# Choosing row blocks by predicated copies inside PSUM, and moving row hats between VectorE and ScalarE, in a deformable-convolution block

## The chip, the cores and the metric

The kernel runs on the 8 cores of one Trainium2 chip. Each core computes one of the 8 images of the batch, with the same program and no exchange between cores. The time is device microseconds of the slowest core; lower is better.

## What is computed

`x` has shape (8, 64, 16, 16). A channel norm is followed by a deformable 3x3 convolution, and then by a sparse mixture of experts on the tokens. Cut to what matters here:

```python
off  = conv2d(x, w_off, b_off)                 # (B, G=8, KK=9, 2, H, W): where each tap reads
attn = softmax(conv2d(x, w_attn, b_attn))      # over the 9 taps, for each group
samp = bilinear_sample(xg, base_y + off_y, base_x + off_x)   # 8 channels for each group, tap and pixel
x    = x + einsum('bgnkhw,bgkhw,ognk->bohw', samp, attn, w_out) + b_out
t    = _ln_t(tokens(x));  t = tokens(x) + top2_experts(t, w1, w2, w3)
```

A bilinear sample is a sum over rows r and columns c of `hat(y - r) * hat(x - c) * image[r, c]`, with `hat(d) = max(0, 1 - |d|)`.

## The kernel before, in words

A core holds one image of 256 tokens (pixels) as `TILES` = 2 tiles of 128 partitions. For each tile there are 9 taps x 8 groups = 72 samples (`SAMPLES`) for each token.

The 16 image rows are covered by 5 windows (`WINS`) of 4 rows (`ROWS`), each 3 rows (`STEP`) after the one before. `beyond` holds for each sample four flags: does its row lie at or past row 3, 6, 9, 12? Their sum `wcount` is the window, `trow` the position in that window. `hrow` becomes the row hats, in the steps of `ROWS_OF`: beyond, count, trow, drow (distance to each of the 4 rows), arow (its absolute value), hrow (1 minus it, cut at 0). The samples go through this in three chunks: `a` is taps 0 and 1 of tile 0 (64 values a partition), `b` is taps 2 to 8 of tile 0 (224 values), `c` is all of tile 1 (288 values). `row_weights(piece)` on VectorE (L527) multiplies row hats by attention shares. The column hats are made in the same way in `hcol` by parts of a tile (`COL_PARTS`): `col_distances(j, part)` on GpSimd (L364), then `abs_columns` (L860) and `hat_columns` (L868) on ScalarE.

A unit is one tap of one tile: 18 units, worked in 9 groups n of two. For each group:

- `build(n)` (L289) multiplies row weights by column hats into `wgt`, 1024 values a partition; VectorE does groups 0 and 1, GpSimd groups 2 to 8. It waits for `s_wrow` and `s_hcol`.
- TensorE transposes it into PSUM (L1010 for groups 0 and 1, `split_transposes` L1023 for the others).
- ScalarE copies it to `wgt_t` (`evacuate` L833, `evacuate_group` L826). `split_transposes(n + 1)` waits until the evacuation of group n is done, since it writes the same banks.
- `window_products(n)` (L1042) multiplies by the image windows `win` into two PSUM banks, each of 8 slots of 8 channels x 5 windows. Two pairs of banks alternate, so from group 2 on it waits for the pick of group n - 2.
- `pick(n)` takes the window that each sample lies in. Window 0 is copied to `samp` (VectorE L577 for groups 0 to 3, ScalarE L816 for the others), and then four predicated copies on VectorE (L594) overwrite it by windows 1 to 4 where the flag is set.

TensorE's order is written out: `split_transposes(n + 1)`, `window_products(n)`. After group 5 come the transposes of tile 0's samples, after group 8 `y_transpose(0)` (L1081), the gate's logits (L1087), and then the experts (`hidden` L1105, `expert_out` L1120). Every engine runs its calls in the order of the text, with semaphores between engines. The orders on VectorE, ScalarE and GpSimd are plain lists of such calls. Two lines of GpSimd's stood so:

```python
            col_distances(0, 1)
            row_distances(POOL_CHUNK)      # drow of chunk b
            col_distances(0, 2)
            col_distances(1, 0)
            col_distances(1, 1)
            build(2)
```

Of the kernel before, what the change touches and what calls it, by code (L numbers as in the profile page):

```python
# [61 lines left out]
POOL_CHUNK = "b"  # L62
# [5 lines left out]
VECTOR_BASES = 4  # L68
# [30 lines left out]
def block_kernel(nc, x_tokens, w_pos, w_xl, positions, small, w_out, gate, gate_bias, w1, w2, w3, out):  # L99
    with ExitStack() as ctx:  # L100
# [45 lines left out]
        trow_b = sb("trow_b", [P, SAMPLES - 2 * G])  # L146
# [94 lines left out]
        s_base = sem("s_base")  # L241
        s_base_first = sem("s_base_first")
# [10 lines left out]
        s_pick = sem("s_pick")  # L253
        s_st = sem("s_st")
# [76 lines left out]
        def _(pool):  # L331
# [41 lines left out]
            def first_shares():  # L373

                pool.wait_ge(s_pick, WINS - 1)
# [17 lines left out]
            def row_distances(c):  # L393

                j, lo, hi = CHUNKS[c]
                shape = [P, hi - lo, ROWS]
                pool.wait_ge(s_rows[c], ROWS_OF["trow"])
                nc.gpsimd.tensor_tensor(hrow[:, j, lo:hi], trow_b[:].unsqueeze(2).broadcast_to(shape),
                                        row_no.unsqueeze(1).broadcast_to(shape), ALU.subtract).then_inc(s_rows[c], 1)
# [3 lines left out]
            row_distances(POOL_CHUNK)  # L403
            col_distances(0, 2)
            col_distances(1, 0)
            col_distances(1, 1)
            build(2)
            build(3)
            build(4)
            col_distances(1, 2)  # L410
            build(5)
# [44 lines left out]
        def _(dve):  # L456
# [31 lines left out]
            def rows(c, step):  # L488
# [14 lines left out]
                if step == "trow":  # L503
                    dve.wait_ge(done, ROWS_OF["count"])
                    if c == POOL_CHUNK:
                        trow = trow_b[:]
# [7 lines left out]
            def row_weights(piece):  # L514
# [9 lines left out]
                else:  # L524
# [3 lines left out]
                    row_factors(first, last), hrow[:, j, lo:hi], 1.0,  # L528
# [43 lines left out]
            def first_window(n):  # L572

                dve.wait_ge(s_mm, 2 * n + 2)
                bank = MM_BANK + 2 * (n % 2)
                slots = banks[:, bank:bank + 2, :].rearrange("p u (g x) -> p (u g) x", x=SLOT)
                nc.vector.tensor_copy(samp[:, 2 * n:2 * n + 2].rearrange("p u g c -> p (u g) c"),  # L577
                                      slots[:, :, 0:CW].rearrange("p s (c v) -> p s c v", v=WINS)[:, :, :, 0]
                                      ).then_inc(s_base_first, 1)

            def pick(n):

                if n < VECTOR_BASES:
                    dve.wait_ge(s_base_first, n + 1)
                else:
                    dve.wait_ge(s_base, n + 1 - VECTOR_BASES)
                bank = MM_BANK + 2 * (n % 2)
                slots = banks[:, bank:bank + 2, :].rearrange("p u (g x) -> p (u g) x", x=SLOT)
                from_window = slots[:, :, 0:CW].rearrange("p s (c v) -> p s c v", v=WINS)
                past = beyond[:].rearrange("p j s v -> p (j s) v").bitcast(U32)  # L590
                for v in range(1, WINS):
                    if v > 1:
                        dve.wait_ge(s_pick, (WINS - 1) * n + v - 1)
                    nc.vector.copy_predicated(  # L594
                        samp[:, 2 * n:2 * n + 2].rearrange("p u g c -> p (u g) c"),
                        past[:, 2 * G * n:2 * G * (n + 1), v - 1].unsqueeze(2).broadcast_to([P, 2 * G, CG]),
                        from_window[:, :, :, v]).then_inc(s_pick, 1)
# [62 lines left out]
            for step in ("beyond", "count", "trow", "drow"):  # L660
                rows("a", step)
            rows("b", "beyond")
            first_columns()
            soft(0, "amax")
            rows("b", "count")
            soft(0, "ash")
            rows("b", "trow")
# [3 lines left out]
            for step in ("asum", "arec", "ashare"):  # L671
                soft(0, step)
# [4 lines left out]
            rows("c", "beyond")  # L677
            soft(1, "ash")
            for step in ("count", "trow"):
                rows("c", step)  # L680
            soft(1, "asum")
            rows("c", "drow")
            soft(1, "arec")
            first_window(0)
            soft(1, "ashare")
            row_weights(3)
            pick(0)
            for n in range(1, VECTOR_BASES):
                first_window(n)
                pick(n)  # L690
            pick(4)
            pick(5)
            pick(6)
# [89 lines left out]
        def _(act):  # L783
# [17 lines left out]
            def row_weights(c):  # L801
# [4 lines left out]
                nc.scalar.activation(hrow[:, j, lo:hi], hrow[:, j, lo:hi], ACT.Abs).then_inc(done, 1)  # L806
                act.wait_ge(done, ROWS_OF["arow"])
# [3 lines left out]
            def first_window(n):  # L811

                act.wait_ge(s_mm, 2 * n + 2)
                bank = MM_BANK + 2 * (n % 2)
                slots = banks[:, bank:bank + 2, :].rearrange("p u (g x) -> p (u g) x", x=SLOT)
                nc.scalar.activation(samp[:, 2 * n:2 * n + 2].rearrange("p u g c -> p (u g) c"),  # L816
                                     slots[:, :, 0:CW].rearrange("p s (c v) -> p s c v", v=WINS)[:, :, :, 0],
# [398 lines left out]
```

## Time and profile before

| | |
|---|---|
| time, median of 3 runs | 56.84 us (56.71 to 56.92) |
| the profiled execution's own time | 56.91 us |
| its span, slowest core (core 3) | 55.0 us (cores 54.2 to 55.0) |
| busy: PE, DVE, ACT, POOL | 47.4, 39.5, 29.8, 28.9 us |
| chain that ended last, by engine | PE 54%, DVE 18%, ACT 17% |

The profile is of one execution. All times below are from the start of the span of core 3. PE is TensorE, DVE VectorE, ACT ScalarE, POOL GpSimd. In a timeline a row gives the start, the busy time and the call, and in brackets how long the engine had been idle and what released it. Instructions with no wait between them overlap by some 0.1 us at their ends.

### The profile page before, as it was taken

Reading aid. Unit: us, or ns where it says so; the run is one execution under the profiler, and the core shown is the slowest. Engines: PE = TensorE matmul, PEld = TensorE weight load, DVE = VectorE, ACT = ScalarE, POOL = GpSimd, SP = SyncE. Lnnn points to the kernel's source line nnn. Section 1 sums busy time; section 2 is a strip of 40 time slices with the busy share of each in tenths; the row PEclk is TensorE's granted clock in tenths of the full one; section 3 lists DMA queues with packets and bytes.
Section 4 is the critical chain, followed back from the end, with each engine's and each line's share of the span. In section 5 each row is a group of like instructions: output and inputs, shape, how many; then the busy total and the mean of one; then the engine's idle time right before and its main releaser. Section 6 shows DMA issues by size and latency. Waiting matters only on the chain.

```text
span 55.0 us, 2156 instructions; the slowest of 8 cores (54.2 to 55.0 us)
## 1 busy us (share of the span) xinstructions
PE 47.4 (86%) x864; PEld 40.2 (73%) x864; DVE 39.5 (72%) x145; ACT 29.8 (54%) x66; POOL 28.9 (52%) x44
## 2 busy tenths in 40 slices
PE   2999699998881989999999999699999999999500
PEld 1674499986661968988979988597788989878300
DVE  3743669795897597975844585868979689979750
ACT  0350406799959939998669282987231442142200
POOL 4308600979899199999996003021030771387400
PEclk9999999999999999999999999999999999999985
DMA  0595277999920000000000000000000000001001
GB/s 0 128 108 148 84 107 214 232 190 182 313 50 0 12 0 0 0 0 12 0 0 18 0 0 0 0 12 0 0 0 6 0 12 0 0 0 34 1 0 24
DMA packets 1554, 2.60 MB, mean 47 GB/s; under 512 B 772, under 2 KB 1160, under 8 KB 1416
## 3 DMA queue, kind: packets, MB, share of 16 engines
q1 hardware_dynamic: 1248, 2.07, 17.0%
q10 hardware_dynamic: 296, 0.39, 4.6%
q8 instruction: 7, 0.11, 0.9%
q14 instruction: 3, 0.02, 0.2%
HBM read 2.39 MB, written 0.07 MB: 45 GB/s over the span
## 4 chain that ended last, share of the span: by engine, by line
PE 54%; DVE 18%; ACT 17%; issue 5%; POOL 1%; DVEq 0%
PE banks L1105 15%; PE banks L1042 11%; PE banks L945 8%; PE banks L1023 6%; PE banks L1120 6%; DVE samp L594 5%; ACT silu L929 3%; ACT wgt_t L833 3%; ACT hcol L868 3%; DVE wgt L289 2%; ACT hcol L860 2%; ACT wgt_t L826 2%; PE banks L972 2%; DVE partial L738 1%; PE banks L1075 1%
## 5 line engine op out<-in xcount | busy, mean ns | idle before, releaser
L289 POOL TENSOR_TENSOR wgt<-wrow,hcol 128x1024 f32<-128x1024 f32 x7 | 13.4, 1937 | 1.4 <-DVE wrow L527 1.3
L594 DVE COPY_PREDICATED samp<-beyond,banks 128x128 f32<-128x128 uint32 x36 | 10.8, 303 | 3.6 <-ACT samp L816 2.6
L1042 PE MATMUL banks<-win,wgt_t 128*64 128x80 f32 x288 | 12.2, 236 | 0.4 <-ACT wgt_t L833 0.3
L1042 PEld LDWEIGHTS banks<-win,wgt_t 128*64 128x64 f32 x288 | 10.6, 137 | 1.4 <-issue 0.5
L929 ACT ACTIVATE silu<-banks 128x512 f32<-128x512 f32 (+1 forms) x9 | 4.9, 550 | 9.1 <-PE banks L1105 8.3
L1105 PE MATMUL banks<-y_ch,w12s 64*128 64x128 f32 x128 | 9.4, 284 | 0.1
L826 ACT ACTIVATE wgt_t<-banks 128x512 f32<-128x512 f32 x14 | 7.6, 593 | 2.3 <-PE banks L1023 2.3
L1105 PEld LDWEIGHTS banks<-y_ch,w12s 64*128 64x128 f32 x128 | 7.9, 187 | 0.6 <-issue 0.2
L945 PE MATMUL banks<-warm 128*128 128x256 bf16 x30 | 6.0, 371 | 1.1 <-DVE warm L457 1.1
L707 DVE TENSOR_TENSOR hid<-silu,banks 128x512 f32<-128x512 f32 (+1 forms) x9 | 5.6, 626 | 1.6 <-ACT silu L929 1.5
L1023 PE MATMUL banks<-ident,wgt 64*128 64x64 f32 x112 | 5.0, 227 | 1.6 <-ACT wgt_t L833 1.4
L1120 PE MATMUL banks<-w3s,hid 128*64 128x64 f32 x128 | 5.7, 229 | 0.6 <-DVE hid L707 0.6
L364 POOL TENSOR_TENSOR hcol<-px,cst 128x384 f32<-128x384 f32 (+1 forms) x5 | 4.4, 884 | 3.5 <-DVE px L566 3.2
L1023 PEld LDWEIGHTS banks<-ident,wgt 64*128 64x128 f32 x112 | 4.2, 139 | 2.6 <-issue 2.1
L1120 PEld LDWEIGHTS banks<-w3s,hid 128*64 128x64 f32 x128 | 4.5, 137 | 2.0 <-DVE hid L707 1.4
L945 PEld LDWEIGHTS banks<-warm 128*128 128x128 bf16 x30 | 3.8, 132 | 2.4 <-DVE warm L457 1.1
L423 POOL TENSOR_TENSOR total<-total,scaled 128x256 f32<-128x256 f32 x4 | 2.9, 726 | 4.0 <-DVE disp L657 2.0
L385 POOL TENSOR_TENSOR rstd<-var_eps,minus_half 128x1 f32<-128x1 f32 x2 | 1.1, 550 | 6.6 <-DVE var_eps L614 6.6
L860 ACT ACTIVATE hcol<-hcol 128x384 f32<-128x384 f32 (+2 forms) x6 | 3.1, 522 | 0.2 <-DVE hcol L564 0.2
L868 ACT ACTIVATE hcol<-hcol 128x384 f32<-128x384 f32 (+2 forms) x6 | 3.1, 516 | 0.1
L289 DVE TENSOR_TENSOR wgt<-banks,hcol 128x512 f32<-128x512 f32 (+1 forms) x3 | 2.5, 866 | 0.8 <-ACT hcol L868 0.6
L391 POOL TENSOR_TENSOR gexp<-euler,gdif 128x1 f32<-128x1 f32 x2 | 1.1, 548 | 3.4 <-DVE gdif L637 3.4
(110 smaller groups left out, 68.6 us busy)
## 6 DMA issues: line engine op xcount, KB each, us to landing
w12s<-in_w SPq DMA_DIRECT2D x2, 512.0 KB, 6.5
w3s<-in_w SPq DMA_DIRECT2D x1, 512.0 KB, 9.2
wxl<-in_w_xl ACTq DMA_DIRECT2D x1, 360.0 KB, 4.7
wp<-in_w_pos SPq DMA_DIRECT2D x1, 180.0 KB, 3.7
wo<-in_w_out SPq DMA_DIRECT2D x1, 160.0 KB, 7.2
x_tok<-in_x SPq DMA_DIRECT2D x1, 64.0 KB, 2.8
out_tokens<-result SPq DMA_DIRECT2D x2, 32.0 KB, 2.7
cst<-in_small ACTq DMA_DIRECT2D x1, 20.0 KB, 3.0
```

Of the source, the lines that this page charges most:

```text
L289: return eng.tensor_tensor(wgt[n % WGT_BUFS][:, lo:hi], row_factors(units[0], units[-1] + 1).unsqueeze(3).broadcast_to(shape), hcol[:, s, ...
L364: nc.gpsimd.tensor_tensor(hcol[:, SAMPLES * j + lo:SAMPLES * j + hi, :], px[:, j, lo:hi].unsqueeze(2).broadcast_to(shape), col_no.unsqueez ...
L594: nc.vector.copy_predicated(samp[:, 2 * n:2 * n + 2].rearrange("p u g c -> p (u g) c"), past[:, 2 * G * n:2 * G * (n + 1), v - 1].unsqueez ...
L707: nc.vector.tensor_tensor(hid[q % 2][:, 0:width], silu[q % 2][:, 0:width], banks[:, H2_BANK + q % 2, 0:width], ALU.mult).then_inc(s_hid, 1)
L826: nc.scalar.activation(wgt_t[:, first:first + 2, :, tokens], banks[:, TR_BANK + h, :] .rearrange("p (u a t) -> p u a t", u=2, a=PAIRS), AC ...
L868: nc.scalar.activation(cols, cols, ACT.Relu, bias=1.0, scale=-1.0).then_inc(s_hcol, 1)
L929: nc.scalar.activation(silu[q % 2][:, 0:width], banks[:, H1_BANK + q % 2, 0:width], ACT.Silu).then_inc(s_silu, 1)
L945: nc.tensor.matmul(banks[:, MM_BANK, 0:2 * P], warm[:, 0:P], warm[:, 0:2 * P], start=True, stop=True)
L1023: last = nc.tensor.transpose(banks[:, TR_BANK + h, col:col + C], wgt[n % WGT_BUFS][tokens, g:g + 2] .rearrange("p g r w -> p (g r w)"), id ...
L1042: last = nc.tensor.matmul(slots[half, :, 0:CW], wgt_t[:, u % EVAC_BUFS, a, half], win[:, a], start=True, stop=True)
L1105: last = nc.tensor.matmul(banks[:, bank + q % 2, P * i:P * (i + 1)], w12[rows, first + i, :], y_ch[rows, j], start=True, stop=True)
L1120: last = nc.tensor.matmul(banks[half, EO_BANK + q % 2, C * i:C * (i + 1)], hid[q % 2][:, tokens], w3s[:, first + i, :], start=True, stop=True)
```

## The change

**Pick.** For each group one predicated copy writes windows 1 and 3 over windows 0 and 2 inside PSUM (256 elements, flags 0 and 2), a second one writes window 4 over window 2 (flag 3), a plain copy moves window 0 to `samp`, and a third predicated copy writes window 2 over it (flag 1). ScalarE's and VectorE's `first_window` are gone.

**Row hats.** Chunk a's arow and hrow go from ScalarE to VectorE, as does chunk c's hrow. Chunk b's drow goes from GpSimd to VectorE, with `trow` in PSUM. ScalarE makes chunk b's two steps right after the first column hats.

**Orders.** VectorE, ScalarE and GpSimd get new orders. On GpSimd `col_distances(1, 1)` comes behind `build(3)`, and `build(5)` ahead of `col_distances(1, 2)`.

```diff
+                if step == "arow":
+                    dve.wait_ge(done, ROWS_OF["drow"])
+                    nc.vector.scalar_tensor_tensor(hrow[:, j, lo:hi], hrow[:, j, lo:hi], -1.0, hrow[:, j, lo:hi],
+                                                   ALU.mult, ALU.max).then_inc(done, 1)
+                if step == "hrow":
+                    dve.wait_ge(done, ROWS_OF["arow"])
+                    nc.vector.tensor_scalar(hrow[:, j, lo:hi], hrow[:, j, lo:hi], 1.0, 1.0, ALU.min,
+                                            ALU.subtract).then_inc(done, 1)
...
-                    row_factors(first, last), hrow[:, j, lo:hi], 1.0,
+                    row_factors(first, last), hrow[:, j, lo:hi], -1.0 if c in "ac" else 1.0,
...
+                of = slots[:, :, 0:CW].rearrange("p s (c v) -> p s c v", v=WINS)
+                picked = samp[:, 2 * n:2 * n + 2].rearrange("p u g c -> p (u g) c")
+                ours = slice(2 * G * n, 2 * G * (n + 1))
+                dve.wait_ge(s_mm, 2 * n + 2)
+                nc.vector.copy_predicated(of[:, :, :, 0:4:2],
+                                          past[:, ours, 0:3:2].unsqueeze(2).broadcast_to([P, 2 * G, CG, 2]),
+                                          of[:, :, :, 1:4:2]).then_inc(s_pairs, 1)
+                dve.wait_ge(s_pairs, n + 1)
+                nc.vector.copy_predicated(of[:, :, :, 2], past[:, ours, 3].unsqueeze(2).broadcast_to([P, 2 * G, CG]),
+                                          of[:, :, :, 4]).then_inc(s_upper, 1)
+                nc.vector.tensor_copy(picked, of[:, :, :, 0]).then_inc(s_lower, 1)
+                dve.wait_ge(s_upper, n + 1)
+                dve.wait_ge(s_lower, n + 1)
+                nc.vector.copy_predicated(picked, past[:, ours, 1].unsqueeze(2).broadcast_to([P, 2 * G, CG]),
+                                          of[:, :, :, 2]).then_inc(s_pick, 1)
```

The orders after the change:

```
VectorE: rows a beyond; b beyond; a count; b count; a trow; b trow; first_columns; b drow; soft(0) amax;
         a drow; soft(0) ash; a arow; a hrow; row_weights(0); build(0) in two; soft(0) asum; c beyond;
         soft(0) arec, ashare; row_weights(1), (2); build(1); soft(1) amax; c count; soft(1) ash; c trow;
         c drow; soft(1) asum, arec, ashare; c hrow; row_weights(3); pick(0) to pick(6); x1 ... y; pick(7), (8)
ScalarE: abs_columns(0,0); exponentials(0); hat_columns(0,0); row_weights(b); abs_columns(0,1);
         copy_centres; hat_columns(0,1); copy_windows; evacuate(0), (1); abs_columns(0,2); hat_columns(0,2);
         exponentials(1); evacuate(2), (3); row_weights(c), arow alone; abs_columns(1,0); hat_columns(1,0);
         then by group as before, without first_window
GpSimd:  col_distances(0,1), (0,2), (1,0); build(2), (3); col_distances(1,1); build(4), (5);
         col_distances(1,2); build(6); first_shares; build(7), (8)
```

## Rows read from the trace of the kernel before

**Rows 1.** Windows of core 3: length, busy time by engine (count), PEclk, DMA share, GB/s.
```profile
20.00:28.00 8.00, 7.97 (x194) 7.21 (x195) 5.76 (x20) 6.46 (x14) 8.00 (x7) 1.00 0.01 2
39.00:48.00 9.00, 9.00 (x167) 7.91 (x165) 7.81 (x29) 2.56 (x5) 3.23 (x6) 1.00 0.01 3
```

**Rows 2.** The chain that ended last, where the group loop begins: start, length, what.
```profile
19.93 0.71 PE banks L1023 x16
```

**Rows 3.** Timeline of TensorE: transposes of groups 2 and 6, then the first hidden layers.
```profile
17.74 0.71 PE L1023 MATMUL banks<-ident,wgt 64*128 64x64 f32 x16 [1.39 <-ACT wgt_t L833]
...
25.87 0.72 PE L1023 MATMUL banks<-ident,wgt 64*128 64x64 f32 x16
...
35.37 2.06 PE L1105 MATMUL banks<-y_ch,w12s 64*128 64x128 f32 x32
```

**Rows 4.** Timeline of ScalarE, from the first exponentials to the last column hats.
```profile
10.02 0.23 ACT L799 ACTIVATE banks<-ash 128x72 f32<-128x72 f32 x1 [0.29 <-DVE ash L543]
...
13.74 0.59 ACT L833 ACTIVATE wgt_t<-banks 128x512 f32<-128x512 f32 x1
...
15.95 0.60 ACT L833 ACTIVATE wgt_t<-banks 128x512 f32<-128x512 f32 x1 [0.65 <-PE banks L1010]
...
17.48 0.44 ACT L806 ACTIVATE hrow<-hrow 128x288 f32<-128x288 f32 x1
...
18.72 1.06 ACT L826 ACTIVATE wgt_t<-banks 128x512 f32<-128x512 f32 x2
...
23.63 0.53 ACT L860 ACTIVATE hcol<-hcol 128x384 f32<-128x384 f32 x1
```

**Rows 5.** Timeline of VectorE, from the first softmax to the last two picks.
```profile
9.76 0.22 DVE L543 TENSOR_TENSOR ash<-banks,amax 128x72 f32<-128x72 f32 x1
...
10.69 1.29 DVE L289 TENSOR_TENSOR wgt<-banks,hcol 128x512 f32<-128x512 f32 x2
...
12.39 0.24 DVE L556 TENSOR_TENSOR banks<-banks,arec 128x72 f32<-128x72 f32 x1
12.88 0.23 DVE L527 SCALAR_TENSOR_TENSOR banks<-hrow,banks 128x64 f32<-128x64 f32 x1 [0.24 <-ACT hrow L808]
...
15.26 0.45 DVE L498 TENSOR_TENSOR beyond<-banks,cst 128x288 f32<-128x288 f32 x1
...
18.43 0.46 DVE L527 SCALAR_TENSOR_TENSOR wrow<-hrow,banks 128x288 f32<-128x288 f32 x1 [0.72 <-ACT hrow L808]
...
33.81 2.50 DVE L594 COPY_PREDICATED samp<-beyond,banks 128x128 f32<-128x128 uint32 x8
```

**Rows 6.** Timeline of GpSimd, from the first column distances to the last.
```profile
9.56 1.06 POOL L364 TENSOR_TENSOR hcol<-px,cst 128x512 f32<-128x512 f32 x1 [3.17 <-DVE px L566]
...
14.01 3.81 POOL L289 TENSOR_TENSOR wgt<-wrow,hcol 128x1024 f32<-128x1024 f32 x2 [0.16 <-ACT hcol L868]
19.11 1.93 POOL L289 TENSOR_TENSOR wgt<-wrow,hcol 128x1024 f32<-128x1024 f32 x1 [1.28 <-DVE wrow L527]
21.00 0.84 POOL L364 TENSOR_TENSOR hcol<-px,cst 128x384 f32<-128x384 f32 x1
```

**Rows 7.** The copies of the picks by line: ns min/median/max, first and last start.
```profile
L594 DVE COPY_PREDICATED samp<-beyond,banks x36: 293/303/313, 18.8 to 36.0; 128x128 f32<-128x128 uint32 x36
...
L577 DVE COPY samp<-banks x4: 239/287/293, 17.3 to 23.9; 128x128 f32<-128x128 f32 x4
```

**Rows 8.** VectorE operations on SBUF alone, with GpSimd's beside them (timeline, then by line).
```profile
44.23 0.72 POOL L423 TENSOR_TENSOR total<-total,scaled 128x256 f32<-128x256 f32 x1 [0.31 <-DVE scaled L720]
...
L637 DVE TENSOR_TENSOR gdif<-top x2: 158/325/492, 36.6 to 44.5; 128x1 f32<-128x1 f32 x2
...
L653 DVE TENSOR_SCALAR hotp<-cst,top_nof,gp x4: 286/289/290, 38.6 to 47.0; 128x16 f32<-128x16 f32 x4
...
L473 DVE TENSOR_SCALAR xn<-x_tok,moments,rstd x2: 341/344/346, 5.1 to 5.4; 128x128 f32<-128x128 f32 x2
...
L355 POOL TENSOR_SCALAR_AFFINE_SELECT sel<-sel x6: 231/236/325, 5.1 to 6.2; 128x64 f32<-128x64 f32 x6
```

More of the change, by code:

```diff
@@ L391, in gate_exp @@
                 nc.gpsimd.tensor_tensor(gexp[:, j], euler[:], gdif[:, j], ALU.pow).then_inc(s_gexp, 1)
[L393 to L399, printed above, removed]
             pool.wait_ge(s_cst, 16)
             col_distances(0, 1)
-            row_distances(POOL_CHUNK)
             col_distances(0, 2)
             col_distances(1, 0)
-            col_distances(1, 1)
             build(2)
             build(3)
+            col_distances(1, 1)
             build(4)
+            build(5)
             col_distances(1, 2)
-            build(5)
             build(6)
@@ L570, in build, with pick @@
                 build_weights(nc.vector, n, units).then_inc(s_wgt[n], 1)
[L572 to L574 removed]
+            past = beyond[:].rearrange("p j s v -> p (j s) v").bitcast(U32)
+            def pick(n):
                 bank = MM_BANK + 2 * (n % 2)
                 slots = banks[:, bank:bank + 2, :].rearrange("p u (g x) -> p (u g) x", x=SLOT)
[L577 to L579 removed]
@@ L581, in pick @@
[L581 to L597, printed above, removed]
+                of = slots[:, :, 0:CW].rearrange("p s (c v) -> p s c v", v=WINS)
@@ L659, in _ @@
             route_steps = list(ROUTE.value)
-            for step in ("beyond", "count", "trow", "drow"):
-                rows("a", step)
+            rows("a", "beyond")
             rows("b", "beyond")
+            rows("a", "count")
+            rows("b", "count")
+            rows("a", "trow")
+            rows("b", "trow")
             first_columns()
+            rows("b", "drow")
             soft(0, "amax")
-            rows("b", "count")
+            rows("a", "drow")
             soft(0, "ash")
-            rows("b", "trow")
+            rows("a", "arow")
+            rows("a", "hrow")
             row_weights(0)
@@ L670, in _ @@
             build(0, (1,))
-            for step in ("asum", "arec", "ashare"):
-                soft(0, step)
+            soft(0, "asum")
+            rows("c", "beyond")
+            soft(0, "arec")
+            soft(0, "ashare")
             row_weights(1)
@@ L676, in _ @@
             soft(1, "amax")
-            rows("c", "beyond")
+            rows("c", "count")
             soft(1, "ash")
-            for step in ("count", "trow"):
-                rows("c", step)
+            rows("c", "trow")
+            rows("c", "drow")
             soft(1, "asum")
-            rows("c", "drow")
             soft(1, "arec")
-            first_window(0)
             soft(1, "ashare")
+            rows("c", "hrow")
             row_weights(3)
             pick(0)
-            for n in range(1, VECTOR_BASES):
-                first_window(n)
+            for n in range(1, 7):
                 pick(n)
-            pick(4)
-            pick(5)
-            pick(6)
             for step in ("x1", "stats", "moments", "eps", "y"):
@@ L910, in _ @@
                         evacuate_group(n + 1)
-                if n >= VECTOR_BASES:
-                    first_window(n)
                 if n in (2, 3):
```

40 lines of the change are left out of this document (15 added, 25 removed).

## The prediction, made blind

> **What bounds the kernel now.** I read the windows first. From 20 to 28 us TensorE is busy 7.97 of 8.00 us, and from 39 to 48 us 9.00 of 9.00, at the full granted clock [rows 1]. So from the third group on a faster engine elsewhere gives nothing by itself; what counts is when TensorE's loop starts, and whether it has to stop later. The chain of waits tells what starts it: TensorE's transposes of group 3 at 19.93 [rows 2], behind ScalarE's two evacuations of group 2, which end at 19.78 [rows 4]. The three groups from there to 25.87 [rows 3] take 1.98 us each. VectorE was busy 5.76 of the same 8 us [rows 1], so the picks are not what TensorE waits for.
>
> The timelines say what is close to becoming a wait. ScalarE is a nearly unbroken queue from its first exponentials (10.02) to the evacuation of group 2 (18.72 to 19.78), with one idle stretch of 0.65 us ahead of 15.95 [rows 4]. GpSimd is busy for all of 20 to 28 us [rows 1]. Its last `col_distances` ended at 21.84 [rows 6], and ScalarE reached the Abs that needs it only at 23.63 [rows 4]: 1.8 us of slack. Behind that Abs stand the Relu and the evacuation of group 5, and behind those TensorE's transposes of group 6, at 25.87 [rows 3], with no slack of TensorE's own.
>
> **The picks.** Before: a copy of 0.29 us and four predicated copies of 0.30 [rows 7], one behind the other, 1.65 us with the gaps of 0.03. After: one of 256 elements, one of 128, a plain copy, one of 128. The trace has no predicated copy of 256 elements and none that writes PSUM. Lower bound 0.30 (as for 128), upper 0.61 (two of them); I take 0.44, the 128 further elements at 1.04 ns, which is VectorE's pace between 72 elements (`ash`, 0.22 us) and 288 (chunk c's `beyond`, 0.45 us) [rows 5]. The pick is then 0.44 + 0.30 + 0.29 + 0.30 less one overlap of 0.09, plus waits, 1.30 us: 0.35 us shorter. Its worth is nothing: the cover is TensorE's 1.98 us a group, and only a pick of over 1.98 us would break it. Nor does the end gain. Pick 7, the first half of the 2.50 us that start at 33.81 [rows 5], was done at 35.1, and hidden(0) came at 35.37 [rows 3], behind the gate's logits as well. `y_transpose(0)` stands behind window products 8 in TensorE's order, so an earlier y gives nothing. I take 0, bounds 0 and -0.25 (the gap after pick 7).
>
> ScalarE's five `first_window` copies go too (0.28 us each). They lie where ScalarE waits for TensorE, after 25.9 us: 0.
>
> **ScalarE's queue.** From the first exponentials to the end of evacuation 1 (14.33 [rows 4]) it runs the same calls in another order: no change in sum. After that, chunk c's Relu leaves the queue (0.44 busy, 0.35 with its overlap; it is as long as the Abs at 17.48 [rows 4]). The second exponentials (0.15) now fall into the idle stretch ahead of evacuation 2. Against that, the first exponentials come later. Between the px copy and `ash` stood the count of chunk b, and now stand b's drow and a's drow: `ash` starts at 9.90 and not 9.76 [rows 5], +0.14. Sum -0.36: if nothing else were late, group 2's evacuations would end at 19.42 and all behind them move by -0.36 us. Bounds -0.6 and -0.1.
>
> **Chunk a on VectorE, where it goes wrong.** The arow step is an operation with two SBUF inputs, issued at 10.03, behind `ash`. GpSimd's col_distances(0,1) runs from 9.56 to 10.62 [rows 6] at the same time, and this does not change, as it hangs on px. What that does is in the trace: `gdif`, also with two SBUF inputs, takes 158 ns with GpSimd idle, but 492 ns at 44.5 to 45.0, and GpSimd's add beside it runs from 44.23 to 44.95 [rows 8]. It ended as GpSimd did. So arow ends near 10.64, in place of 10.25.
>
> Next is hrow, a tensor_scalar from SBUF to SBUF. By then col_distances(0,2) is running: without the 0.56 us of chunk b's distances in between it starts at 10.58 and takes 0.84, to 11.42. Does a tensor_scalar collide as well? Two with pointer scalars take 289 ns for 16 elements (`hotp`) and 344 ns for 128 (`xn`), 0.5 ns an element and not the 1.04 above, so it reads by two ways at once [rows 8]. While the two `xn` ran, one of GpSimd's six selects took 325 ns where most took 236 [rows 8]: they do disturb each other. Against it, `xn` was itself not stretched. The Trainium skill, "SBUF — State Buffer", section "Who interferes with whom", rules that a VectorE operation in a two-port mode and one of GpSimd exclude each other for the whole instruction, whoever is first; by that rule hrow waits, by `xn` alone it would not, and the sums are the forecast and the first rival below. I take the wait: hrow ends at 11.5 (bounds 10.85 and 11.6). Should GpSimd keep its turn at 10.6 instead, arow ends at 11.44 and hrow at 11.65, almost the same.
>
> From there: row_weights(0) 0.23 [rows 5] ends at 11.77, the two halves of build(0) take 1.29 behind a gap of 0.1 and end at 13.15, where they ended at 11.98. From there to the end of row_weights(2): asum, arec and ashare took 0.65 (11.98 to 12.63), the two row_weights (the first is at 12.88) 0.45 with a gap of 0.03, and chunk c's beyond is put in between at 0.36 to the next start (0.45 busy [rows 5]), of which 0.13 falls in the wait for asum. That is 1.36 us, so 14.50. On the path of ScalarE and TensorE this is mostly hidden: build(1) ends at 15.66, TensorE's transposes of group 1 start at 15.71 (15.26 before), evacuation 2 at 16.46 behind the second exponentials, evacuation 3 ends at 17.53, the transposes of group 2 come at 17.67 (17.74 before), Abs c, Abs and Relu of the columns follow, and group 2's evacuations end at 19.80 against 19.78. The -0.36 is eaten up, and no more than that.
>
> **GpSimd's new order is what then comes late.** build(2) starts 0.22 behind row_weights(2), as build(4) did behind row_weights(3) (18.89 to 19.11 [rows 5, 6]): 14.72. GpSimd then has no gap: two builds at 1.89 from start to start, col_distances(1,1) 0.80, build(4) and build(5) 1.89 each. row_weights(3) is in time: Abs c ends at 17.87, hrow of chunk c meets build(3), which ends at 18.54, and ends with it, row_weights(3) 0.46 later, at 19.03, with the 0.22 at 19.25; build(4) is due at 19.30. So col_distances(1,2) starts at 14.72 + 3.78 + 0.80 + 3.78 = 23.08 and ends at 23.92. ScalarE wants it at 23.63 plus 0.02: its Abs starts at 23.95, 0.32 late. Behind it wait the Relu, evacuation 5, and TensorE's transposes of group 6: 26.19 in place of 25.87. Everything behind on TensorE is a closed queue and keeps the +0.32; the builds 6 to 8 still come 0.3 us or more ahead of their transposes.
>
> Sum: 0 for the picks, +0.32 at group 6. On the profiled execution 56.91 + 0.32 = 57.23; the median of the runs is 0.07 below that execution, so **57.15 us**. The likeliest case's own range is 56.9 to 57.5.
>
> **Rivals.**
> Faster (chance 0.33): hrow of chunk a does not wait for GpSimd, as `xn` did not. Then it ends at 10.85, build(0) at 12.49, row_weights(2) at 13.85, col_distances(1,2) at 23.27, and ScalarE, now 0.36 early, wants it at 23.27. The -0.36 stands: 56.5 us. The point from which it decides is row_weights(2) ending before about 14.2, where both shifts cancel. For it: `xn`; against it: the pace of 0.5 ns and the stretched select.
>
> Much slower (0.12): chunk c's hrow loses its turn to col_distances(1,1) at 18.5 too. It then ends at 19.36, row_weights(3) at 19.84, build(4) starts at 20.06, col_distances(1,2) ends at 24.68, ScalarE's Abs is 1.08 late: 57.9 us. Pick 0 would also end at 21.1, 0.5 us after window products 2 want it, but that lies within the same 1.08. For it: GpSimd's operations follow each other with no gap; against it: `gdif` got in as soon as GpSimd's add was over.
>
> The copies inside PSUM are slow (0.03): the 256-element one at over 1.1 us (0.44 plus the 0.68 between 1.30 and 1.98) makes VectorE the bound of nine groups; at 1.3 us it would cost some 9 x 0.2 = 1.8 us, 58.6.
>
> Nothing measurable (0.07): the delays cost GpSimd less than I sum, and both shifts cancel: 56.8.
>
> **How the numbers follow.** Forecast 0.45, rivals 0.33, 0.12, 0.03, 0.07. The forecast's +0.32 is close to 0.5%, 0.28 us, which is about what a measurement of this kernel can tell from no change: I count 0.29 of its 0.45 as slower and 0.16 as the same, and of the rival's 0.33 at -0.36, 0.27 as faster and 0.06 as the same. Faster 0.27, same 0.29, slower 0.44. The range takes in the faster rival and its bound of -0.6, and the forecast's upper side to +0.8: 56.3 to 57.65. It leaves out the 0.12 and the 0.03, and little at the lower end.
>
> **What would show it.** Chunk a's arow taking some 0.6 us and its hrow some 0.8 us in VectorE's row, each ending with an operation of GpSimd; if they take 0.2, that step is wrong. Build(0) at 11.9. GpSimd without a gap from 14.7 to its last `col_distances`, and ScalarE idle for 0.3 us ahead of its Abs near 23.9, with TensorE idle as long ahead of group 6. The transposes of group 3 at 19.95; at 19.6 the ScalarE sum stood alone. The predicated copy of 256 elements at 0.44. The forecast is wrong if the two steps run at full pace beside GpSimd, or if GpSimd's distances arrive before ScalarE wants them.

## The result and the profile after

The changed kernel takes 57.27 us in the median of 11 runs (before 56.85, in 11 runs on the same chip). The ratio is 1.0089, with a 95% interval of 1.0068 to 1.0109: slower by 0.5 us. (Executions in which one die ran at a lower clock, or that took over 1.5% more than the kernel's fastest, are left out of the ratios and of the medians below, though not of this first one: here it is one, of 61.04 us.) The profiled execution took 57.77 us; its spans are 54.5 to 55.5 us, and I read core 5 (55.5).

The cores start their first vector work at different times, because the inputs come in at different times. So I measure from the start of the copy that makes `px` to the end of the last sum (`result<-partial`); call that the **inner time**. Both ends on the core shown before, and then on core 5 of after (timeline of VectorE):

```profile
9.19 0.22 DVE L566 COPY px<-banks 128x72 f32<-128x72 f32 x1
...
52.91 0.23 DVE L750 TENSOR_TENSOR result<-partial 128x64 f32<-128x64 f32 x1
```

```profile
9.17 0.22 DVE L562 COPY px<-banks 128x72 f32<-128x72 f32 x1
9.87 0.22 DVE L539 TENSOR_TENSOR ash<-banks,amax 128x72 f32<-128x72 f32 x1
10.01 0.66 DVE L500 SCALAR_TENSOR_TENSOR hrow<-hrow 128x64 f32<-128x64 f32 x1
10.71 0.73 DVE L504 TENSOR_SCALAR hrow<-hrow 128x64 f32<-128x64 f32 x1
...
11.74 1.29 DVE L287 TENSOR_TENSOR wgt<-banks,hcol 128x512 f32<-128x512 f32 x2
...
22.02 0.43 DVE L578 COPY_PREDICATED banks<-beyond,banks 128x256 f32<-128x256 uint32 x1 [0.32 <-PE banks L1025]
22.48 0.29 DVE L582 COPY_PREDICATED banks<-beyond,banks 128x128 f32<-128x128 uint32 x1
22.68 0.28 DVE L584 COPY samp<-banks 128x128 f32<-128x128 f32 x1
23.07 0.31 DVE L587 COPY_PREDICATED samp<-beyond,banks 128x128 f32<-128x128 uint32 x1
...
53.06 0.22 DVE L743 TENSOR_TENSOR result<-partial 128x64 f32<-128x64 f32 x1
```

On every core of either execution the inner time is the same within 0.04 us: 43.96 before, 44.13 after, **+0.17 us**. From the last sum to the end of the span (the **store end**) it is 1.87 to 1.90 us before and 2.05 to 2.38 after, **+0.32** in the mean. (These take the spans to 0.01 us from the traces; the expectations below use a rougher reading of the same, 1.84 to 1.90, 2.05 to 2.35 and +0.28.) The two make +0.49, and the spans of a core, averaged over runs and cores, grew by about as much, 54.65 to 55.12.

Chunk a's two steps take 0.66 and 0.73 us; `build(0)` follows at 11.74. GpSimd's timeline (the number in front is the start, the second the busy time; "x2" two operations in a row):

```profile
9.54 1.85 POOL L362 TENSOR_TENSOR hcol<-px,cst 128x512 f32<-128x512 f32 x2 [3.70 <-DVE px L562]
...
14.70 3.81 POOL L287 TENSOR_TENSOR wgt<-wrow,hcol 128x1024 f32<-128x1024 f32 x2 [1.61 <-DVE wrow L523]
18.48 0.90 POOL L362 TENSOR_TENSOR hcol<-px,cst 128x384 f32<-128x384 f32 x1
19.39 3.81 POOL L287 TENSOR_TENSOR wgt<-wrow,hcol 128x1024 f32<-128x1024 f32 x2
23.17 0.83 POOL L362 TENSOR_TENSOR hcol<-px,cst 128x384 f32<-128x384 f32 x1
```

From 14.70 on it has no gap, and the last distances end at 24.00. ScalarE waits for them, and TensorE for ScalarE (ScalarE's timeline, then TensorE's):

```profile
24.04 0.53 ACT L846 ACTIVATE hcol<-hcol 128x384 f32<-128x384 f32 x1 [0.23 <-POOL hcol L362]
```

```profile
20.00 0.71 PE L1006 MATMUL banks<-ident,wgt 64*128 64x64 f32 x16 [0.30 <-ACT wgt_t L812]
...
26.24 0.71 PE L1006 MATMUL banks<-ident,wgt 64*128 64x64 f32 x16 [0.31 <-ACT wgt_t L812]
...
35.25 0.39 PE L1070 MATMUL banks<-gw,y_ch 64*128 64x16 f32 x2 [0.37 <-ACT y_ch L835]
35.52 0.38 PE L1088 MATMUL banks<-y_ch,w12s 64*128 64x128 f32 x2
```

Measured from px, group 3's transposes moved from 10.74 [rows 2] to 10.83 and group 6's from 16.68 to 17.07, +0.39, but hidden(0) only from 26.18 to 26.35, +0.17. In between 0.22 us came back. TensorE's window from 20 to 28 us, which was full before [rows 1], shows the missing 0.3 us:

```profile
20.00:28.00 8.00, 7.67 (x192) 7.00 (x192) 5.12 (x18) 6.07 (x12) 8.00 (x6) 1.00 0.01 2
```

**The 0.22 that came back.** Before, pick 6 had to wait for ScalarE's copy of window 0 (VectorE's timeline of before, core 3):

```profile
30.79 1.31 DVE L594 COPY_PREDICATED samp<-beyond,banks 128x128 f32<-128x128 uint32 x4 [1.27 <-ACT samp L816]
32.00 0.22 DVE L604 TENSOR_TENSOR x<-banks,x_tok 128x64 f32<-128x64 f32 x1
...
33.55 0.35 DVE L618 TENSOR_SCALAR y_tok<-x,moments,rstd 128x128 f32<-128x128 f32 x1 [0.67 <-POOL rstd L385]
```

On after's core 5 it starts right behind TensorE's products:

```profile
30.85 0.43 DVE L578 COPY_PREDICATED banks<-beyond,banks 128x256 f32<-128x256 uint32 x1 [1.24 <-PE banks L1025]
...
32.11 0.22 DVE L595 TENSOR_TENSOR x<-banks,x_tok 128x64 f32<-128x64 f32 x1
```

`y_tok` comes at 33.66 and pick 7 ends at 35.27. Against group 6's transposes, `x` stands 6.13 us behind them before and 5.87 after. The gate's logits did not come earlier; before, TensorE had them at

```profile
34.88 0.39 PE L1087 MATMUL banks<-gw,y_ch 64*128 64x16 f32 x2 [0.37 <-ACT y_ch L849]
```

which is 25.69 behind px, and after at 26.08, so up to there the whole +0.39 of group 6 stands. What shrank is the step from the logits to hidden(0): 0.49 us before (34.88 to 35.37), 0.27 after (35.25 to 35.52). `hidden(0)` waits for pick 7. So before, the chain to hidden(0) was pick 6, `x`, the norm, `y_tok`, pick 7, not the gate's logits, and the change takes some 0.25 us out of it: not by a shorter pick (pick 7 takes 1.35 us from start to end, before 1.27), but by the ScalarE copy that no longer stands ahead of it. After, both paths arrive nearly together: with fewer waits ahead of it (experiment 5) the step is 0.22 us, so only some 0.05 more was to be had.

**The end.** Behind the last sum only the second of the two stores and the end of the program are left. Core 0's DMA queues and issues (packets, MB; the last row ends with the median us to landing), before, then after:

```profile
q14 instruction: 3, 0.02, 0.2%
...
out_tokens<-result SPq DMA_DIRECT2D x2, 32.0 KB, 1.5
```

```profile
q14 instruction: 4, 0.03, 0.3%
...
out_tokens<-result SPq DMA_DIRECT2D x2, 32.0 KB, 1.6
```

One packet more of instructions (q14 is the DMA queue on which they come), and a later landing (1.7 us on core 5). The windows of core 0 (DMA share and GB/s last), before, then after:

```profile
53.00:53.50 0.50, 0.00 (x0) 0.00 (x0) 0.00 (x0) 0.00 (x0) 0.00 (x0) 1.00 0.03 7
53.50:54.00 0.50, 0.00 (x0) 0.00 (x0) 0.00 (x0) 0.00 (x0) 0.00 (x0) 1.00 0.27 58
```

```profile
53.00:53.50 0.50, 0.00 (x0) 0.00 (x0) 0.00 (x0) 0.00 (x0) 0.00 (x0) 1.00 0.06 16
53.50:54.00 0.50, 0.00 (x0) 0.00 (x0) 0.00 (x0) 0.00 (x0) 0.00 (x0) 1.00 0.30 66
```

16 GB/s for 0.5 us are 8 KB, just ahead of the store's 32 KB, with every engine idle. This transfer is the extra packet: it starts 0.33 to 0.64 us behind the last sum and takes 0.31 to 0.58 us. The store's first packets start 0.81 to 0.87 us behind the sum in both kernels. On five cores the fetch is still under way then, and the store end is 2.20 to 2.38; on the other three it is just over (at 0.66 to 0.85), and the store end is 2.05 to 2.10. The store's data are through at most 0.13 us later than before. Its landing is counted in sixteen parts: fifteen come by 1.53 us behind the sum, as before (1.51), and the last one at 1.65 to 1.99 instead of 1.47 to 1.51. The end of the span hangs on that one. No core of before has such a fetch there.

### The profile page after: what moved, and what is told of

Read it like the earlier page. It is cut to its first block, busy times and chain, and to the rows that moved or that the text cites. A ratio compares the mean times of both kernels' runs of the same rounds, so it can differ in the third digit from the quotient of the medians.

```text
span 55.3 us, 2156 instructions; the slowest of 8 cores (54.5 to 55.5 us)
## 1 busy us (share of the span) xinstructions
PE 47.1 (85%) x864; PEld 40.2 (73%) x864; DVE 40.6 (73%) x145; ACT 27.6 (50%) x58; POOL 28.4 (51%) x43
## 4 chain that ended last, share of the span: by engine, by line
PE 51%; DVE 13%; issue 11%; POOL 11%; ACT 7%; POOLq 0%; DVEq 0%
PE banks L1088 15%; PE banks L1025 9%; PE banks L928 8%; POOL wgt L287 8%; PE banks L1103 6%; PE banks L955 4%; PE banks L1006 4%; ACT silu L912 3%; POOL hcol L362 3%; PE banks L1058 2%; ACT wgt_t L812 2%; DVE partial L731 1%; DVE hrow L504 1%; DVE hid L700 1%; DVE wgt L287 1%
## 5 line engine op out<-in xcount | busy, mean ns | idle before, releaser
L578 DVE COPY_PREDICATED banks<-beyond,banks 128x256 f32<-128x256 uint32 x9 | 3.8, 426 | 3.7 <-PE banks L1025 3.7
L587 DVE COPY_PREDICATED samp<-beyond,banks 128x128 f32<-128x128 uint32 x9 | 2.7, 305 | 0.9
L993 PE MATMUL banks<-ident,wgt 128*128 128x128 f32 x16 | 2.3, 283 | 0.9 <-DVE wgt L287 0.9
```

The source lines that it names most:

```text
L578: nc.vector.copy_predicated(of[:, :, :, 0:4:2], past[:, ours, 0:3:2].unsqueeze(2).broadcast_to([P, 2 * G, CG, 2]), of[:, :, :, 1:4:2]).the ...
```

## The experiments

Ratios are against the kernel before, run beside each, and times are medians; before was 56.8 us each time. Inner times and store ends are read from one profiled execution of each kernel. Every kernel computes the same outputs. "Outside" is an execution's time less its longest span, in the median: 1.85 us before, 1.8 after.

**1. Chunk a back on ScalarE.** VectorE's first steps go back to the order of before too (chunk a's first, `first_columns` and amax ahead of b's count), all but b's drow, which stays on VectorE. The picks and all else are as after.

```diff
-                    row_factors(first, last), hrow[:, j, lo:hi], -1.0 if c in "ac" else 1.0,
+                    row_factors(first, last), hrow[:, j, lo:hi], -1.0 if c == "c" else 1.0,
...
-            rows("a", "arow")
-            rows("a", "hrow")
...
             exponentials(0)
+            row_weights("a")      # ahead of abs_columns(0, 0); a's steps first on VectorE
```

> The changed kernel with chunk a's two steps back on ScalarE and chunk a's steps first on VectorE, as before. Theory 1 (the two steps on VectorE wait for GpSimd, and everything late follows from build(0)): build(0) starts near 10.7 us again, build(2) on GpSimd near 13.6, the last column distances end near 22.9 and ScalarE waits for nothing there; ScalarE's queue is 0.36 to 0.50 us shorter than before, and hidden(0) gains 0.2 behind the earlier pick 7: 56.2 us, up to 56.5 if the store at the end stays 0.25 longer as in the changed kernel's profile. Rival 2 (GpSimd's new order alone is the cause, whatever chunk a does): the stall ahead of group 6 stays at 0.3 us, 57.0 us or more. Rival 3 (the picks in PSUM cost time): 57.0 or more, too.

Measured: 56.46 us, ratio 0.9927 (0.989 to 0.9965); inner time 43.24, 0.89 less than after; store end 1.87 to 1.96. VectorE of core 5 has nothing to wait for now:

```profile
9.00 0.22 DVE L562 COPY px<-banks 128x72 f32<-128x72 f32 x1
...
10.51 0.69 DVE L287 TENSOR_TENSOR wgt<-banks,hcol 128x512 f32<-128x512 f32 x1
```

`build(0)` starts 1.51 us behind px (2.57 after), group 3's transposes come 10.21 behind it and group 6's 16.19, without a stall: the last distances start at 22.12 and end at 22.95, in time for ScalarE at 22.99. With the two steps and the order around them undone, the other parts together gain 0.72 us of inner time: chunk a is the whole loss, and more. How much of the 0.89 is the steps and how much the order this run alone does not tell; experiment 4, which keeps the order, does.

**2. GpSimd's old order** (`col_distances(1, 1)` ahead of `build(2)`, `build(5)` behind `col_distances(1, 2)`, rest as after):

```diff
+            col_distances(1, 1)
             build(2)
             build(3)
-            col_distances(1, 1)
             build(4)
-            build(5)
             col_distances(1, 2)
+            build(5)
```

> The changed kernel with GpSimd's old order: col_distances(1,1) ahead of build(2), and col_distances(1,2) ahead of build(5). Theory 1: chunk a's steps still take 0.66 and 0.73 us and build(0) still starts at 11.74, but the last column distances end near 21.9, so ScalarE's wait of 0.2 us and TensorE's of 0.31 us ahead of group 6 are gone: 0.31 us less than the changed kernel, 56.95 us. Rival 2 (order alone is the cause): the same here, so it is a_on_scalar that tells them apart; together they say whether both are needed. Rival 4 (the last distances are not what ScalarE waits for): no change, 57.25.

Measured: 57.18 us, ratio 1.0073 (1.0033 to 1.0114), inner time 43.93 (-0.20 against after), store end 2.05 to 2.34. GpSimd of core 0:

```profile
14.73 3.82 POOL L287 TENSOR_TENSOR wgt<-wrow,hcol 128x1024 f32<-128x1024 f32 x2 [0.81 <-DVE wrow L523]
19.42 1.93 POOL L287 TENSOR_TENSOR wgt<-wrow,hcol 128x1024 f32<-128x1024 f32 x1 [0.87 <-DVE wrow L523]
21.30 0.84 POOL L362 TENSOR_TENSOR hcol<-px,cst 128x384 f32<-128x384 f32 x1
```

The last distances end at 22.14, the stall ahead of group 6 is gone (16.87 behind px against 17.07), and it was this order that made it. That is two thirds of the 0.31 expected: 0.09 of lateness is there at group 3 already (10.83), and 0.10 more comes between groups 4 and 5. With the stall chunk a's steps on VectorE cost the inner time 0.89, without it 0.69.

**3. The picks alone** on the kernel before:

```diff
+                nc.vector.copy_predicated(of[:, :, :, 0:4:2],
+                                          past[:, ours, 0:3:2].unsqueeze(2).broadcast_to([P, 2 * G, CG, 2]),
+                                          of[:, :, :, 1:4:2]).then_inc(s_pairs, 1)
...
-                first_window(n)
```

> The kernel before with the new pick alone, nothing else changed. The prediction on record: 0, bounds 0 and -0.25. After the trace of the changed kernel: hidden(0) follows the gate's logits by 0.27 us where it was 0.49, so 0.2 us less than before, 56.65 us. Rival 3 (copies in PSUM cost time somewhere): 56.9 or more. If the longer store at the end of the changed kernel (2.05 to 2.35 us from the last sum to the end of the span, 1.84 to 1.90 before) hangs on the picks, it shows here too.

Measured: 56.94 us, ratio 0.9999 (0.9955 to 1.0043), inner time 43.74, -0.22. VectorE and TensorE of core 0 (px at 9.15):

```profile
30.45 0.43 DVE L583 COPY_PREDICATED banks<-beyond,banks 128x256 f32<-128x256 uint32 x1 [1.24 <-PE banks L1022]
...
31.71 0.22 DVE L600 TENSOR_TENSOR x<-banks,x_tok 128x64 f32<-128x64 f32 x1
```

```profile
34.85 0.39 PE L1067 MATMUL banks<-gw,y_ch 64*128 64x16 f32 x2 [0.37 <-ACT y_ch L831]
35.13 0.72 PE L1085 MATMUL banks<-y_ch,w12s 64*128 64x128 f32 x8
```

Group 6's transposes stand where they stood (25.84 - 9.15 = 16.69), and so do the gate's logits (25.70), but hidden(0) comes 25.98 behind px instead of 26.18. The gain is the picks', and it is in the inner time; the interval of the ratio is too wide to show it in the time.

**4. Only arow's and hrow's operands changed**: chunk a's distances are also written to PSUM, arow takes one input from each memory, hrow reads PSUM.

```diff
+                        nc.vector.tensor_tensor(hat_a, trow..., row_no..., ALU.subtract)     # hat_a: in PSUM
-                    nc.vector.scalar_tensor_tensor(hrow[:, j, lo:hi], hrow[:, j, lo:hi], -1.0, hrow[:, j, lo:hi],
+                    nc.vector.scalar_tensor_tensor(hat_a, hat_a, -1.0, hrow[:, j, lo:hi],
-                    nc.vector.tensor_scalar(hrow[:, j, lo:hi], hrow[:, j, lo:hi], 1.0, 1.0, ALU.min,
+                    nc.vector.tensor_scalar(hrow[:, j, lo:hi], hat_a, 1.0, 1.0, ALU.min,
```

> The changed kernel with chunk a's distances written a second time, into PSUM, so that arow has one input in SBUF and one in PSUM, and hrow reads PSUM alone: still both steps on VectorE, still beside GpSimd, one operation more. Theory 1 (what costs time is that both steps use SBUF in two ways while GpSimd works): arow takes 0.23 us and hrow under 0.25, build(0) starts near 10.95, no stall ahead of group 6, 56.4 us (56.7 with the longer store). Rival 5 (VectorE is slow there for another reason, as GpSimd's load on SBUF in general): both keep 0.6 us or more, 57.3 us.

VectorE and GpSimd of core 3:

```profile
10.11 0.22 DVE L503 SCALAR_TENSOR_TENSOR banks<-banks,hrow 128x64 f32<-128x64 f32 x1
10.36 0.23 DVE L508 TENSOR_SCALAR hrow<-banks 128x64 f32<-128x64 f32 x1
10.90 1.29 DVE L289 TENSOR_TENSOR wgt<-banks,hcol 128x512 f32<-128x512 f32 x2
...
51.44 0.47 DVE L738 SCALAR_TENSOR_TENSOR partial<-banks,disp,partial 128x64 f32<-128x64 f32 x2
52.22 0.47 DVE L738 SCALAR_TENSOR_TENSOR partial<-banks,disp,partial 128x64 f32<-128x64 f32 x2 [0.30 <-DVE partial L738]
```

```profile
9.50 1.85 POOL L364 TENSOR_TENSOR hcol<-px,cst 128x512 f32<-128x512 f32 x2 [3.23 <-DVE px L569]
```

The same operations on the same values, with GpSimd as busy beside them: 0.22 us in place of 0.66, 0.23 in place of 0.73. That settles that the two waited for GpSimd, and that SBUF operands made them wait. The Trainium skill, "SBUF — State Buffer", section "Who interferes with whom", has it so: two SBUF inputs, or a two-port mode, contend with a GpSimd instruction that reads SBUF, one SBUF input at one port does not; the rows of both kernels agree.

hidden(0) came 25.65 behind px, 0.70 less than after (0.88 less in experiment 1: so 0.70 is the two steps' wait alone, and the 0.18 left is their place on VectorE and the order). But the inner time fell by only 0.32, to 43.81, and the time to 57.17 (ratio 1.0026, 0.9984 to 1.0068). 0.38 us were lost behind hidden(0), and the last row of VectorE shows 0.30 of them: idle in the middle of its last four additions, where it waits for nothing but itself. The 8 KB fetch now starts 0.1 us ahead of the last sum's end to 0.2 us behind it, some 0.4 us earlier than in after, and is over 0.3 us or more ahead of the store's first packets; the store end is short again, 1.87 to 1.96.

**5. Fewer waits**: the second predicated copy and the plain copy share one semaphore, 9 waits fewer on VectorE. This moves the place at which VectorE's stream needs its next fetch.

```diff
-                                          of[:, :, :, 4]).then_inc(s_upper, 1)
+                                          of[:, :, :, 4]).then_inc(s_lower, 1)
-                dve.wait_ge(s_upper, n + 1)
-                dve.wait_ge(s_lower, n + 1)
+                dve.wait_ge(s_lower, 2 * n + 2)
```

> The changed kernel, with the second predicated copy and the plain copy of each pick counting on one semaphore, so that VectorE waits once and not twice ahead of the last copy: nine wait instructions fewer in its stream, the work and its order as they are. Theory 6 (the changed kernel's VectorE stream reaches into one more 8 KB block of instructions; its fetch falls 0.35 to 0.6 us behind the last sum and makes the end come 0.28 us later): from the px copy to the last sum 44.1 us as in the changed kernel, the end 1.85 us behind the last sum and not 2.05 to 2.35, mean span of the cores 54.85 us (55.12 in the changed kernel), some 57.0 us. Rival 7 (the longer end comes from the copies in PSUM or from the new orders, not from the stream's length): the end stays at 2.05 us or more.

Measured: inner time 44.08, store end 1.87 to 1.91 as in the kernel before, mean span 54.84: all as the fetch theory had it. In core 0 nothing moves ahead of the store, where after had its 8 KB:

```profile
53.50:54.00 0.50, 0.00 (x0) 0.00 (x0) 0.00 (x0) 0.00 (x0) 0.00 (x0) 1.00 0.00 0
```

But the time was 57.66 us, ratio 1.0134 (1.0093 to 1.0176), higher than after's. The spans fell and the part outside them rose, from 1.8 to 2.46 us. The 8 KB fetch, where the records still hold it (four cores), now starts 4.1 us behind the last sum, beyond the span. That the time would follow the span was a miss.

**6. Both, 4 and 5.**

> a_psum with the same nine waits fewer. There a fetch of 8 KB lay at the last sum, VectorE stood idle for 0.30 us between its last additions, and 0.38 us were lost between hidden(0) and the last sum. Theory 6: the idle time is gone, from the px copy to the last sum 43.42 us (before 43.96, a_psum 43.81), mean span 54.15 us, 56.35 us. Rival 7: 43.8 us again, 56.9 us.

Inner time 43.36 to 43.40: the idle stretch between the additions is gone with the 9 waits, so it hung on the length of VectorE's stream and not on the data, and the gain of 4 stands whole. That the fetch makes it isn't shown: in 4 its transfer starts 0.7 us behind the idle stretch. Mean span 54.04. Time 56.93, ratio 1.001 (0.998 to 1.0041), as the outside rose to 2.62.

**7. Both, 1 and 5.**

> a_on_scalar (chunk a's two steps on ScalarE) with the same nine waits fewer. From the px copy to the last sum 43.24 us as in a_on_scalar. Theory 6: the last fetch, 1.2 to 1.5 us behind the last sum there, goes out past the end of the span or away; span the same, 54.0 us on the mean, and 56.2 to 56.5 us.

Inner time 43.19, the shortest of all, mean span 53.9; time 56.74, ratio 0.9994 (0.9966 to 1.0021), outside 2.54. So the version with the shortest spans doesn't beat the kernel before.

**8. Only hrow of chunk a on ScalarE**, arow staying on VectorE:

```diff
-            rows("a", "hrow")
+            nc.scalar.activation(hrow[:, 0, 0:2 * G], hrow[:, 0, 0:2 * G], ACT.Relu, bias=1.0, scale=-1.0)
```

> The changed kernel with chunk a's arow on VectorE but its hrow back on ScalarE, right behind the first exponentials. Theory 1 (both steps wait for GpSimd, one after the other): arow takes 0.66 us again, hrow 0.26 us on ScalarE, build(0) starts 0.3 us earlier than in the changed kernel (2.6 us there from the px copy), the last column distances end 0.3 us earlier, and of TensorE's wait ahead of group 6 little is left; 43.75 us from the px copy to the last sum (44.13 in the changed kernel). Rival 8 (arow's wait alone is the cost): build(0) starts at 2.5 us or later and 44.1 us.

VectorE and ScalarE of core 0:

```profile
9.98 0.66 DVE L500 SCALAR_TENSOR_TENSOR hrow<-hrow 128x64 f32<-128x64 f32 x1
...
11.34 1.29 DVE L287 TENSOR_TENSOR wgt<-banks,hcol 128x512 f32<-128x512 f32 x2
```

```profile
10.67 0.26 ACT L873 ACTIVATE hrow<-hrow 128x64 f32<-128x64 f32 x1 [0.34 <-DVE hrow L500]
```

arow still ends with GpSimd's first operation, then ScalarE takes 0.26 us and not 0.73. `build(0)` starts 2.20 behind px (2.57), group 6 comes at 16.81, inner time 43.87 (I had expected 43.75). The 8 KB fetch starts 0.38 to 0.64 us behind the last sum, as in after, and the store end is 2.17 to 2.36; time 57.05, ratio 1.0032 (1.0006 to 1.0058). Half of the wait is arow's and half hrow's; to take out one half gives 0.26 of the 0.89 us.

**9 to 11. The place of the fetch alone.** One-column memsets are put on VectorE, where it waits for inputs anyway; they make its stream longer and add no work behind them. 24 of them (14 and 10) and 12 (8 and 4) in the kernel of experiment 1, and 24 in after:

```diff
+            for i in range(14):
+                nc.vector.memset(filler[:, i:i + 1], 0.0)
             dve.wait_ge(s_rstd, 1)
...
+            for i in range(14, 24):
+                nc.vector.memset(filler[:, i:i + 1], 0.0)
             dve.wait_ge(s_xt, 1)
```

> a_on_scalar with 24 one-column memsets added on VectorE in two places where it waits (ahead of the first deviation and of the image transposes): more instructions in its stream, nothing else. Theory 6 (each 8 KB of the stream that VectorE runs into costs some 0.3 to 0.4 us, inside or behind the span, unless it falls into a wait): the late fetch moves from 1.2 us behind the last sum to some 2 to 4 us ahead of it; 43.25 us from the px copy to the last sum if it falls into a wait (43.6 if not), the end 1.85 us behind the last sum, the time outside the spans 1.86 us as before and not 2.2: 56.0 us. Rival 7: nothing moves, 56.45 us.

> The same with 12 memsets. Theory 6: the fetch falls within 1 to 2 us ahead of the last sum, among VectorE's last additions, and costs what it cost in a_psum: 43.6 us from the px copy to the last sum, 56.4 us. Rival 7: as a_on_scalar, 43.25 and 56.45 us.

> The changed kernel with the same 24 memsets. Theory 6: the fetch at 0.4 us behind the last sum is gone from there, the end comes 1.85 us behind the last sum (2.05 to 2.35 in the changed kernel); 44.13 us from the px copy to the last sum, or 44.4 if the fetch falls outside a wait; mean span 54.85 us, time 57.0 us. Rival 7: end at 2.05 us or more, 57.3 us.

| | time us | ratio (95%) | inner | store end | mean span | outside |
|---|---|---|---|---|---|---|
| before | 56.8 | 1 | 43.96 | 1.87 to 1.90 | 54.6 | 1.85 |
| after | 57.27 | 1.0089 (1.0068, 1.0109) | 44.13 | 2.05 to 2.38 | 55.12 | 1.8 |
| 1, chunk a on ScalarE | 56.46 | 0.9927 (0.989, 0.9965) | 43.24 | 1.87 to 1.96 | 53.96 | 2.18 |
| 9, 1 with 24 memsets | 56.09 | 0.9882 (0.9832, 0.9932) | 43.26 | 1.87 to 1.90 | 54.02 | 1.81 |
| 10, 1 with 12 memsets | 56.53 | 0.9943 (0.9907, 0.9979) | 43.45 | 1.87 to 1.91 | 54.15 | 2.13 |
| 11, after with 24 | 57.08 | 1.0063 (1.0025, 1.0101) | 44.14 | 1.87 to 1.90 | 54.86 | 1.91 |

11 does what the fetch theory says for the span: the 8 KB fetch is gone from the last 6 us, the inner time stays, the store end falls by 0.3 and the mean span by 0.26. The time is 57.08 (57.0 expected); its interval overlaps with after's, so that the time fell too is not shown. What is left against the kernel before is 0.0063, or 0.36 us (0.14 to 0.57); the inner time accounts for 0.18 of it.

9 is the fastest kernel of the study, 0.67 us below before; its last 8 KB fetch stands 4.7 us ahead of the last sum. Its interval, from five executions, overlaps with that of 1, so a gain over 1 is not shown.

In 10 the fetch stands 2.9 us ahead of the last sum, and the inner time is 0.21 longer than in 1, by something else. VectorE of core 0 (px at 8.76), ahead of `row_weights(2)`, where both of its inputs had been there for `row_weights(1)` already:

```profile
13.07 0.32 DVE L528 SCALAR_TENSOR_TENSOR wrow<-hrow,banks 128x160 f32<-128x160 f32 x1 [0.28 <-issue]
```

The bracket says that it was idle for 0.28 us and waited for nothing that the profile shows: a stretch between two operations of its own, as in 4, at another place. GpSimd's `build(2)` therefore starts 4.87 us behind px and not 4.48 as in 1, the last column distances come late again, ScalarE waits for them, and group 6 stands 16.40 behind px (16.19 in 1). In 9 there is such a stretch too, 0.20 us ahead of `build(0)`, and there it costs the inner time nothing. So the length of VectorE's stream can cost time inside the span as well, and the memsets are not free of it.

Chunk c's hrow shows the wait for GpSimd once more: it ends some 0.17 us behind the end of `build(3)` in both, and that end comes 0.21 later in 10 (first row 9, second 10, core 0 of each). It delays nothing, as `build(4)` waits for `col_distances(1, 1)` anyway.

```profile
16.46 0.47 DVE L509 TENSOR_SCALAR hrow<-hrow 128x288 f32<-128x288 f32 x1 [0.60 <-ACT hrow L800]
```

```profile
16.92 0.68 DVE L509 TENSOR_SCALAR hrow<-hrow 128x288 f32<-128x288 f32 x1 [0.47 <-ACT hrow L800]
```

## Why the prediction was right, and where it was not

57.27 us against a forecast of 57.15, inside the range and on the side that had the most chance. The chain on the way in, up to group 6, held step by step. Behind it two terms were missing, -0.22 and +0.32, and the total is near only because they nearly cancel; that was luck.

- **Chunk a's arow and hrow wait for GpSimd.** Right. Forecast ends 10.64 and 11.5, measured 10.67 and 11.44; `build(0)` 11.87 against 11.74. Experiment 4 shows that it is GpSimd and the SBUF operands, and what that costs up to hidden(0) (0.70 us); 1 gives the cost with the order (0.89). The faster rival (hrow at full pace) falls.
- **ScalarE's -0.36 is eaten up.** Right: group 3 came 0.09 later from px. In experiment 1, where nothing is late, it comes 0.53 earlier than before, so there was such a shift to be had.
- **GpSimd's order makes the last distances late.** Right, to 0.1 us: forecast 23.08 to 23.92, ScalarE's Abs 23.95, group 6 at 26.19; measured 23.17 to 24.00, 24.04, 26.24. Experiment 2 takes the stall away with the order alone. The rival in which chunk c's hrow loses a further turn falls: it took 0.74 us and ended at 18.68, with the operation beside it.
- **The predicated copies.** The price is right (0.44 forecast, 0.43 measured; pick 2 takes 1.36, forecast 1.30), and so PSUM as an output is no slower. That they are worth 0 missed: -0.22, within the bounds of that term. The step that failed is the one on ScalarE's `first_window` copies, "They lie where ScalarE waits for TensorE, after 25.9 us: 0". They cost ScalarE nothing, but pick 6 waited for one, and behind pick 6 stand `x`, the norm, `y_tok`, pick 7 and hidden(0). I had read the wait ahead of hidden(0) as the gate's logits', which come first, and had not gone back along VectorE's queue from pick 7.
- **"Everything behind on TensorE is a closed queue and keeps the +0.32."** True as far as the gate's logits, which kept the whole +0.39, and false behind them for that reason: +0.17 reached hidden(0) and the last sum.
- **The end of the span.** Not in the sum at all: +0.32 us from an instruction fetch ahead of the output's store. Experiments 5 and 11 move it away without touching the work, and the store end is 0.3 us shorter in both.

**Open.** What sets the part outside the spans. Within one kernel it lies at two levels, some 1.75 to 2.05 us or 2.1 to 2.9. The upper one came in 1 of 78 executions of before, 2 of 10 of after, 5 of 9 in experiment 1, 6 of 11 in 10, 4 of 12 in 11, none of 5 in 9, and in all 28 of 5, 6 and 7. The medians above mix the two levels, so a difference between two of them (1 and 9, say) can be the draw. The place of the 8 KB fetch does not explain it: with the picks alone it is 3.0 us behind the last sum and the outside 1.93, in after 0.33 to 0.64 behind and 1.8, in 10 it is 2.9 ahead and 2.13, and 7 has none near the end and 2.54. Another transfer of instructions goes with it better, one of 16 KB on queue q8. It starts 1.0 to 3.0 us ahead of the last sum on most cores, but in 5, 6 and 7 it starts 2.8 to 4.1 us behind it on six, eight and eight cores. Over the thirteen profiled executions the outside is 1.76 to 1.91 where no core has it late (4), 1.81 to 2.27 where one or two have (6), and 2.65 to 2.69 in those three. No run changed that transfer by itself, and the profile ends before that part, so the cause stays open. That the 8 KB fetch is one of VectorE's stream is inferred: it moved whenever only VectorE's instruction count did.

## What to carry to other kernels

Before moving a small step to VectorE, look at what GpSimd runs at that moment: with two SBUF inputs (arow), or as a tensor_scalar from SBUF to SBUF (hrow), it ended here only when GpSimd's operation did. (`xn`, a tensor_scalar of the same kind, was not stretched beside GpSimd's selects; why is open.) Give it one PSUM operand, or leave it to ScalarE. When a copy ahead of another engine's step is removed, follow that step's own queue to the next thing that TensorE waits for. And after a change in the number of instructions compare the stretch from the last result to the end of the span by itself, then the time less the span, over many executions: here both moved by more than the work did.

## What the runs showed of the hardware

- A predicated copy of 256 elements inside PSUM takes 0.43 us, one of 128 elements 0.29.
- GpSimd let VectorE in between two operations that followed each other with no gap: arow ended at 10.67, inside GpSimd's pair from 9.54 to 11.39, and hrow at 11.44, with its end.
- An 8 KB fetch of instructions costs by where it falls. Just ahead of the output's store (after) it made the last of the store's sixteen completions 0.15 to 0.5 us late and the span 0.32 us longer; 6.4 us ahead of the last sum (11) it cost nothing.
- With VectorE's stream at particular lengths, VectorE stood idle between two operations of its own that nothing else held up: 0.30 us in 4, 0.28 in 10, 0.20 in 9, each at another place. What makes it is not shown.
- With the same work, the part of the time that no span shows varied from 1.8 to 2.6 us among these kernels, more than the whole change moved the time.
